# Moving the q and k projections within the hand-written schedule of a fused attention layer

## The chip, the cores and the metric

The kernel runs on one core of a Trainium2 chip. The metric is the device time of one launch in microseconds. The core has a matrix engine (TensorE, PE in the rows, with PEld for its weight loads), a vector engine (DVE), a scalar engine (ACT), GpSimd (POOL) and a queue for transfers (SP). Each engine works through its own list of instructions in order; semaphores tie the lists together.

## The reference

Three layers run over a batch of 8 with 256 channels and 512 tokens. Only the first is touched:

```
q  = LN_q((x + pos).T);  kv = LN_kv((ctx + pos).T)        # per batch: 512 x 256
Q, K, V = split16(q @ Wq), split16(kv @ Wk), split16(kv @ Wv)   # 16 heads of 16
c  = softmax(Q @ K.T / 4) @ V
r  = merge(c) @ Wo + q
out = (gelu(LN(r) @ W1 + b1) @ W2 + b2 + r).T
```

The second layer is self and cross attention of the result over 512 channels as tokens' features, the third a network with 2048 hidden features.

## The kernel before

`first_layer` runs the batches as a software pipeline. An iteration `i` of its outer loop (from -2 to 8) has 16 positions `p`. `STEPS[p]` is PE's order of work at a position, written out by hand; a tuple is a step, its second entry the batch relative to `i`, the rest the part. The bodies of ACT, DVE, SP and POOL hold the matching orders as `if p == ...` lines, some before and some after the second unit of the position.

Every position has two *units*, `E0 M0` and `E1 M1`, with filler steps behind each. `E` (`exp_scores`, L416) multiplies K by Q for two heads and a tile of 128 keys into the one buffer `escore`; ACT then takes the exponential into `pt` (`exponentials`, L584). `M` (`max_scores`, L428) computes the same scores the other way round for batch and unit nine positions ahead into the one buffer `mscore`; DVE takes the row maxima (`row_maximum`, L733), which are later laid beside Q as extra rows, so that the exponentials are of differences. The next `E` waits for the exponential before it (`exp_done`), the next `M` for the maximum before it (`max_done`).

The fillers: `q`, `k` (`project`, L499) are two halves of the channels (`m`) of two pieces each (`k`, a matmul over 128 input channels, in fp32, two rows in the profile); ACT copies a finished projection rounded to fp32r (`high_part`, L642), DVE subtracts it from the original (`low_part`, L761), and SP writes both to memory (`put`, L316) and, once q and k of a half are there, reads them back stacked by head (`stack`, L332). `tok` and `chan` are transpositions to tokens and back to channels: of x (0), the context (1) and h (2). After `tok` ACT copies (`keep_tokens`), DVE takes mean and variance (`normalise`, L741 to L746), POOL the inverse root, DVE scales (`apply`, L753); after `chan` ACT writes qnT, kvnT or hT (`to_channels`, L634). `m` transposes maxima, `pv` weighs the values (L445), `ctx` and `ctxT` turn the context (`divide_context`, L778 and L781, divides it by the sums on DVE), `y` is the output projection, `f1` and `f2` the network, with its gelu on ACT (L663, with a table load before and after) at position 8, and `network_out` (L795) on DVE behind each half of f2.

All results of fillers go to four PSUM banks in turn (`a_d`). `uses` lists them in the order of `STEPS`; the k-th use takes bank k mod 4 and `claim` makes PE wait until the use four before it has been read by the last engine that needs it: for q and k that is `low_part`, for ctx `divide_context`, for f2 `network_out`. Two groups of counters are shared: `high[m]` and `low[m]` count k first and then q.

Of the kernel before, what the change touches and what calls it, by code (L numbers as in the profile page):

```python
# [83 lines left out]
def first_layer(nc, sems, x, ctx_in, pos, ident_in, W, hid, *_):  # L84
# [5 lines left out]
    CT = C // P  # L90
# [30 lines left out]
    with ExitStack() as ctx:  # L121
# [3 lines left out]
        def sig(name, per, unit=1):  # L125
# [50 lines left out]
        qk_filled = [sig(f"qk_filled{m}", 2) for m in range(CT)]  # L176
# [49 lines left out]
        }  # L226
        PAIRED = ("ctxT", "tok", "chan")
        PIECED = ("pv", "v", "y", "q", "k", "f1", "f2")
# [1 line left out]
        def unit_of_exp(i, p, j):  # L230
            return i, 2 * p + j

        def unit_of_max(i, p, j):
            n = 2 * (p + LEAD) + j
            return (i, n) if n < UNITS else (i + 1, n - UNITS)
# [19 lines left out]
        read |= {("y", m): (r_done, m + 1) for m in range(CT)}  # L255
        read |= {("tok", s, u): (tok_raw[s], u + 1) for s in range(3) for u in range(2)}
        read |= {("chan", s, c): (chan_done[s], c + 1) for s in range(3) for c in range(CT)}
        read |= {(n, m): (low[m], "kq".index(n) + 1) for n in "qk" for m in range(CT)}
        read |= {("v", u): (v_done, u + 1) for u in range(2)}
        read |= {("f1", m): (f1_raw, m + 1) for m in range(FT)}  # L260
        read |= {("f2", m): (o_done, m + 1) for m in range(CT)}
# [21 lines left out]
        def _(sp):  # L283
# [20 lines left out]
            def fetch(b):  # L304
                if not there(b) or b == 0:
                    return
                for s, src in enumerate((x, ctx_in)):
                    tok_filled[s].need(sp, b - 1, 2)
                    sp.dma_start(xin[s][:], src[b].rearrange("(c p) t -> p c t", p=P)).then_inc(x_in[s].sem, 16)

            def put(b, s, m):
                if not there(b):
                    return
                low[m].need(sp, b, 2 - s)
                for part in range(2):
                    sp.dma_start((scratch_q, scratch_k)[s][b, part, m * P:(m + 1) * P, :],  # L316
                                 parts[s][:, part, m, :].bitcast(F32)).then_inc(parts_out[m].sem, 16)
# [32 lines left out]
                sp.dma_start(hid[b].rearrange("(c p) t -> p c t", p=P), outT[:]).then_inc(o_out.sem, 16)  # L350

            def body(i):
                put(i + 1, 0, 0)
                stack(i, 3)
                maxima(i, 1)
                stack(i + 1, 0)
                maxima(i, 2)
                fetch(i + 3)
                stack(i + 1, 1)
                maxima(i, 3)  # L360
                put(i + 1, 1, 1)
                put(i + 1, 0, 1)
                stack(i + 1, 2)
                maxima(i + 1, 0)
                store(i - 1)
                put(i + 2, 1, 0)

            for i in range(FIRST, LAST + 1):
                body(i)
# [36 lines left out]
        def _(pe_):  # L406
# [122 lines left out]
            def body(i):  # L529
                for p in range(POSITIONS):  # L530
                    for step in STEPS[p]:
                        if isinstance(step, str):
                            j = int(step[1])
                            if step[0] == "E":
                                exp_scores(*unit_of_exp(i, p, j))
                            else:
                                max_scores(*unit_of_max(i, p, j))
                            continue
                        name, b, numbers = step[0], i + step[1], step[2:]
                        if not there(b):  # L540
                            continue
                        if name == "m":
                            turn_maxima(b, *numbers)
                        elif name == "pv":
                            weigh_values(b, *numbers)
                        elif name == "ctx":
                            turn_context(b, *numbers)
                        elif name == "ctxT":
                            context_to_channels(b)
                        elif name == "y":  # L550
                            output(b, *numbers)
                        elif name == "tok":
                            turn_to_tokens(b, *numbers)
                        elif name == "chan":
                            turn_to_channels(b, *numbers)
                        elif name in "qk":
                            if b == 0 and numbers == (0, 0) and name == "k":
                                pe_.wait_ge(qkv_in.sem, 16 * QKV)
                            project(b, "qk".index(name), *numbers)
                        elif name == "v":  # L560
                            values(b, *numbers)
                        elif name == "f1":
                            up(b, *numbers)
                        else:
                            down(b, *numbers)
# [8 lines left out]
        def _(act):  # L574
# [62 lines left out]
            def high_part(b, s, m):  # L637
                if not there(b):
                    return
                parts_out[m].need(act, b - 1, 4)  # L640
                qk_filled[m].need(act, b, 2 - s)
                nc.scalar.activation(parts[s][:, 0, m, :], bank("qk"[s], b, m), ACT.Copy).then_inc(high[m].sem, 1)  # L642

            def values(b, u):
# [22 lines left out]
            def body(i):  # L667
                for p in range(POSITIONS):
# [7 lines left out]
                        context(i - 1)  # L676
                    if p == 4:
                        negative_maxima(i, 2)
                    if p == 6:
                        keep_up(i - 1, 0)  # L680
                    if p == 7:
# [3 lines left out]
                        gelu(i - 1)  # L685
                    if p == 12:
                        negative_maxima(i + 1, 0)
                    if p == 9:
                        high_part(i + 1, 1, 1)
                    if p == 13:  # L690
                        to_channels(i + 2, 1)
                    exponentials(*unit_of_exp(i, p, 1))
                    if p == 0:
                        keep_context(i - 1, 3)
# [11 lines left out]
                        keep_up(i - 1, 3)  # L706
                    if p == 8:
                        keep_context(i, 1)
                    if p == 9:
                        high_part(i + 1, 0, 1)  # L710
                    if p == 12:
                        keep_context(i, 2)
                    if p == 13:
                        to_channels(i + 2, 0)
                    if p == 14:
                        high_part(i + 2, 1, 0)
                    if p == 15:
                        high_part(i + 2, 0, 0)

            for i in range(FIRST, LAST + 1):  # L720
# [6 lines left out]
        def _(dve):  # L727
# [29 lines left out]
            def low_part(b, s, m):  # L757
                if not there(b):
                    return
                high[m].need(dve, b, 2 - s)  # L760
                nc.vector.tensor_tensor(parts[s][:, 1, m, :], bank("qk"[s], b, m), parts[s][:, 0, m, :].bitcast(F32),  # L761
                                        ALU.subtract).then_inc(low[m].sem, 1)

# [40 lines left out]
            def body(i):  # L804
                for p in range(POSITIONS):
# [3 lines left out]
                    if p == 4:  # L809
                        normalise(i - 1, 2)  # L810
                    if p == 5:
                        divide_context(i, 0)
                    if p == 6:
                        normalise(i + 2, 0)
                    if p == 7:
                        normalise(i + 2, 1)
                    if p == 9:
                        low_part(i + 1, 1, 1)
                    if p == 11:
                        network_out(i - 1, 0)  # L820
                    if p == 12:
                        network_out(i - 1, 1)
                    row_maximum(*unit_of_max(i, p, 1))
                    if p == 0:
                        low_maxima(i, 1)
# [4 lines left out]
                    if p == 4:  # L830
                        low_maxima(i, 2)
                        apply(i - 1, 2)
                    if p == 6:
                        apply(i + 2, 0)
                    if p == 7:
                        apply(i + 2, 1)
                    if p == 8:
                        low_maxima(i, 3)
                    if p == 9:
                        low_part(i + 1, 0, 1)  # L840
                        divide_context(i, 1)
                    if p == 12:
                        low_maxima(i + 1, 0)
                    if p == 13:
                        divide_context(i, 2)
                    if p == 14:
                        low_part(i + 2, 1, 0)
                    if p == 15:
                        low_part(i + 2, 0, 0)

            dve.wait_ge(consts_in.sem, 16 * CONSTS)
# [1119 lines left out]
```

## Time and profile before

| | us |
|---|---|
| median of 3 runs | 2076.1 (2075.23 to 2077.97) |
| the profiled execution: time | 2075.23 |
| its span | 2073.4 |
| PE busy in the span | 1848.8 (89%) |
| DVE busy | 1185.4 (57%) |
| ACT busy | 1050.9 (51%) |
| mean granted TensorE clock | 0.946 of full |

The first layer ends near 750 us. Busy shares are averages over three layers; what the change touches is read from the stretch of the first alone. In a timeline a row with xN stands for N instructions in succession, its start is that of the first, and a row of PE has a modelled end that can lie past the start of the next.

### The profile page before, as it was taken

How to read it: one execution, taken by the hardware profiler on the slowest of the kernel's cores; microseconds unless marked ns; L12 is line 12 of the kernel's file. 1: busy time of each engine (PE TensorE's matmuls, PEld its weight loads, DVE VectorE, ACT ScalarE, POOL GpSimd, SP SyncE). 2: the span in 40 equal slices, each digit the busy share in tenths (PEclk: the TensorE clock that was granted, in tenths of full speed). 3: DMA queues.
4: the chain of work that ended last, by engine and by line, in shares of the span. 5: the costliest groups of instructions: out<-in, count | busy, mean ns of one | idle time of the engine just before them, and what ended most of it. 6: DMA issues, size and time to landing. Idle time of an engine off the chain costs nothing. (4 is left out here: it accounts for less than half of the span.)

```text
span 2073.4 us, 32615 instructions
## 1 busy us (share of the span) xinstructions
PE 1848.8 (89%) x12032; PEld 1207.3 (58%) x12032; DVE 1185.4 (57%) x2735; ACT 1050.9 (51%) x2298; POOL 138.0 (7%) x95
## 2 busy tenths in 40 slices
PE   3779999999999864889999999999988749999999
PEld 2324344344443323657776776767656438999988
DVE  5667677676766311656767676766665536333332
ACT  1346666675665621546666666666665433111121
POOL 3010110110000000010001000000000000000000
PEclk7779999999999977799999999999999979999999
DMA  5222323222221008365545454455450333000000
GB/s 163 84 77 74 98 74 98 78 84 88 63 68 63 12 9 274 75 154 121 128 113 128 114 127 123 122 129 125 114 129 27 92 99 122 21 21 21 21 21 21
DMA packets 159374, 185.36 MB, mean 89 GB/s; under 512 B 25072, under 2 KB 115312, under 8 KB 159216
## 3 DMA queue, kind: packets, MB, share of 16 engines
q1 hardware_dynamic: 159216, 183.27, 32.5%
q8 instruction: 97, 1.59, 0.3%
q14 instruction: 61, 0.50, 0.1%
HBM read 119.78 MB, written 63.44 MB: 88 GB/s over the span
## 5 line engine op out<-in xcount | busy, mean ns | idle before, releaser
L733 DVE TENSOR_REDUCE a_mx<-a_mscore 128x2 f32<-128x1024 f32 x256 | 312.9, 1222 | 184.7 <-PE a_mscore L428 183.4
L1393 ACT ACTIVATE b_pr<-b_t,b_nmax 128x256 f32<-128x256 f32 x512 | 253.8, 499 | 182.5 <-DVE b_nmax L1503 182.5
L584 ACT ACTIVATE a_pt<-a_escore 128x1024 f32<-128x1024 f32 x256 | 262.5, 1025 | 163.4 <-PE a_escore L416 162.9
L1499 DVE TENSOR_TENSOR b_t<-b_score,b_mask 128x1024 f32<-128x1024 f32 x128 | 155.9, 1218 | 158.8 <-PE b_score L1281 158.8
L1503 DVE CUSTOM_DVE_ANT_0 b_t<-b_t,b_minus 128x256 f32<-128x256 f32 x512 | 196.7, 439 | 16.9
L1820 ACT ACTIVATE c_gT<-c_d,c_b 128x256 f32<-128x256 f32 x128 | 53.6, 470 | 264.2 <-PE c_d L1745 264.1
L1405 ACT ACTIVATE b_pt<-b_d 128x512 f32<-128x512 f32 x256 | 138.8, 591 | 75.9 <-PE b_d L1293 70.9
L1293 PE MATMUL b_d<-b_ident,b_pr 128*128 128x128 f32 x1024 | 142.4, 280 | 20.1 <-DVE b_cxT L1523 8.0
L416 PEld LDWEIGHTS a_escore<-a_qst,a_kst 50*128 50x128 f32 x512 | 49.6, 190 | 177.8 <-ACT a_pt L584 106.0
L416 PE MATMUL a_escore<-a_qst,a_kst 50*128 50x512 f32 x512 | 132.6, 514 | 22.7 <-ACT a_pt L584 22.5
L428 PE MATMUL a_mscore<-a_kst,a_qst 48*128 48x512 f32 x512 | 117.9, 454 | 36.1 <-DVE a_mx L733 26.5
L1745 PE MATMUL c_d<-c_ln_high,c_w_high 128*128 128x256 f32 x512 | 144.5, 282 | 4.1 <-DVE c_w_low L1870 4.1
L1745 PE MATMUL c_d<-c_ln_high,c_w_low 128*128 128x256 f32 x512 | 143.8, 281 | 0.0
L1745 PE MATMUL c_d<-c_ln_low,c_w_high 128*128 128x256 f32 x512 | 143.8, 281 | 0.0
L1855 DVE CAST c_g_high<-c_gT 128x512 fp32r<-128x512 f32 x64 | 38.8, 606 | 175.6 <-ACT c_gT L1820 175.6
L1293 PEld LDWEIGHTS b_d<-b_ident,b_pr 128*128 128x128 f32 x1024 | 118.0, 143 | 28.3 <-issue 9.5
L1281 PE MATMUL b_score<-b_kst,b_qst 96*128 96x256 f32 x512 | 114.2, 347 | 19.7 <-DMA b_kst<-b_k 19.2
L445 PE MATMUL a_d<-a_pt,a_vaug 128*32 128x512 f32 x1024 | 130.8, 632 | 0.0
L1219 PE MATMUL b_d<-b_lnT,b_wqkv 128*128 128x256 f32 x512 | 125.9, 402 | 3.5 <-ACT b_full L1355 1.9
L1227 PE MATMUL b_d<-b_wout,b_cxT 128*128 128x512 f32 x256 | 115.6, 605 | 6.3 <-ACT b_cxT L1383 5.2
L1219 PEld LDWEIGHTS b_d<-b_lnT,b_wqkv 128*128 128x128 f32 x512 | 99.8, 200 | 24.4 <-issue 4.5
L1307 PE MATMUL b_d<-b_pt,b_val 128*32 128x128 f32 x2048 | 84.2, 283 | 30.6 <-ACT b_lnT L1340 12.7
(137 smaller groups left out, 3252.2 us busy)
## 6 DMA issues: line engine op xcount, KB each, us to landing
b_qst<-b_q SPq DMA_DIRECT2D x96, 256.0 KB, 5.0
b_kst<-b_k SPq DMA_DIRECT2D x96, 256.0 KB, 7.1
b_q<-b_parts SPq DMA_DIRECT2D x64, 256.0 KB, 2.8
b_k<-b_parts SPq DMA_DIRECT2D x64, 256.0 KB, 2.8
a_qst<-a_q_parts SPq DMA_DIRECT2D x192, 64.0 KB, 2.2
a_kst<-a_k_parts SPq DMA_DIRECT2D x192, 64.0 KB, 2.2
a_k_parts<-a_kparts SPq DMA_DIRECT2D x32, 256.0 KB, 2.3
a_q_parts<-a_qparts SPq DMA_DIRECT2D x32, 256.0 KB, 2.4
```

What stands on the lines that cost most here:

```text
L416: mm = nc.tensor.matmul(escore[:, e, :], kst[rows, pair, k * P:(k + 1) * P], qst[rows, pair, :], start=True, stop=True)
L428: mm = nc.tensor.matmul(mscore[:, e, :], qst[rows, pair, q * P:(q + 1) * P], kst[rows, pair, :], start=True, stop=True)
L445: mm = nc.tensor.matmul(at[32 * j:32 * j + 32, :], vaug[:, k, GROUP * g + j, :], pt[:, (b * UNITS + pair * TT + k) % RING, e, :], start=(k ...
L584: nc.scalar.activation(pt[:, at % RING, :, :], escore[:], ACT.Exp, scale=SCALE).then_inc(exp_done.sem, 1)
L733: nc.vector.tensor_reduce(mx[:, q, 2 * pair:2 * pair + 2], mscore[:], AX_X, ALU.max).then_inc(max_done.sem, 1)
L1219: mm = nc.tensor.matmul(at[:, j * S:(j + 1) * S], w[:, k, m:m + P], src[:, k, :], start=(k == 0), stop=(k == KT - 1))
L1293: last = nc.tensor.transpose(at[:, j * P:(j + 1) * P], pr[:, u % 2, j, k * P:(k + 1) * P], ident[:])
L1393: last = nc.scalar.activation(pr[:, u % 2, j, :], t[:, u % 2, j, :], ACT.Exp, scale=-1.0, bias=nmax[:, u, j:j + 1], accum_out=esum[:, u, j ...
L1405: nc.scalar.activation(pt[:, u % 2, k, :], bank(("pt", a, u, k)), ACT.Copy).then_inc(pt_done[a].sem, 1)
L1499: nc.vector.tensor_tensor(t[:, u % 2], score[:, u % 2].rearrange("p x (y n) -> p (x y) n", y=2), mask[a][:, q, :].unsqueeze(1).broadcast_t ...
L1503: last = nc.vector.tensor_tensor_reduce(t[:, u % 2, j, :], t[:, u % 2, j, :], minus[a][:, q, :], -1.0, HUGE, ALU.add, ALU.min, accum_out=n ...
L1745: mm = nc.tensor.matmul(bank[:, j * S:(j + 1) * S], w1[w][:, k, m:m + P], lnp[v][:, k, :], start=(k == 0 and n == 0), stop=(k == KT - 1 an ...
```

## The change

It moves steps, and adds or drops none. q is now projected before k everywhere, and the counters `high[m]`, `low[m]`, and with them the order of `high_part`, `low_part` and `put`, count q first. For the second half of the channels q goes from position 9 to 5, k stays at 9, and f2 no longer starts at 9 but runs over 10, 11 and 13. For the first half q goes from 15 to 14, k from 14 to 15. The channel transposition of the context goes from 13 to 14. On DVE both normalisations of the coming batch start one position earlier, `divide_context(i, 0)` goes behind the second maximum of its position, and `network_out(i - 1, 1)` from 12 to 13. The core of the diff:

```
-            5: ["E0", "M0", ("ctx", 0, 0), ("tok", 2, 1), "E1", "M1", ("chan", -1, 2)],
+            5: ["E0", "M0", ("q", 1, 1, 0), ("q", 1, 1, 1), ("ctx", 0, 0), "E1", "M1", ("tok", 2, 1), ("chan", -1, 2)],
...
-            9: [("k", 1, 1, 0), ("k", 1, 1, 1), ("q", 1, 1, 0), "E0", "M0", ("q", 1, 1, 1), ("ctx", 0, 1), "E1", "M1", ("f2", -1, 0, 0)],
-            10: ["E0", "M0", ("f2", -1, 0, 1), ("f2", -1, 0, 2), "E1", "M1", ("f2", -1, 0, 3)],
-            11: ["E0", "M0", ("f2", -1, 1, 0), ("f2", -1, 1, 1), "E1", "M1", ("f2", -1, 1, 2), ("f2", -1, 1, 3)],
+            9: [("k", 1, 1, 0), ("k", 1, 1, 1), "E0", "M0", ("ctx", 0, 1), "E1", "M1"],
+            10: ["E0", "M0", ("f2", -1, 0, 0), ("f2", -1, 0, 1), "E1", "M1", ("f2", -1, 0, 2)],
+            11: ["E0", "M0", ("f2", -1, 0, 3), ("f2", -1, 1, 0), "E1", "M1", ("f2", -1, 1, 1)],
...
-            13: ["E0", "M0", ("chan", 2, 1), "E1", "M1", ("ctx", 0, 2), ("chan", 2, 0)],
-            14: ["E0", "M0", ("k", 2, 0, 0), "E1", "M1", ("k", 2, 0, 1)],
-            15: ["E0", "M0", ("q", 2, 0, 0), "E1", "M1", ("q", 2, 0, 1)],
+            13: ["E0", "M0", ("f2", -1, 1, 2), ("f2", -1, 1, 3), "E1", "M1", ("ctx", 0, 2), ("chan", 2, 0)],
+            14: ["E0", "M0", ("chan", 2, 1), "E1", "M1", ("q", 2, 0, 0), ("q", 2, 0, 1)],
+            15: ["E0", "M0", ("k", 2, 0, 0), ("k", 2, 0, 1), "E1", "M1"],
```

SP:

```
             def body(i):
-                put(i + 1, 0, 0)
+                put(i + 1, 1, 0)
                 stack(i, 3)
                 maxima(i, 1)
                 stack(i + 1, 0)
                 maxima(i, 2)
+                put(i + 1, 0, 1)
                 fetch(i + 3)
                 stack(i + 1, 1)
                 maxima(i, 3)
                 put(i + 1, 1, 1)
-                put(i + 1, 0, 1)
                 stack(i + 1, 2)
                 maxima(i + 1, 0)
                 store(i - 1)
-                put(i + 2, 1, 0)
+                put(i + 2, 0, 0)
```

ACT, ahead of the second exponential of a position: `high_part(i + 1, 0, 1)` comes to 5, `to_channels(i + 2, 1)` goes from 13 to 14, `high_part(i + 2, 1, 0)` comes to 15. Behind it: `high_part(i + 1, 1, 1)` at 8, behind `keep_context(i, 1)`, and `high_part(i + 2, 0, 0)` at 14. DVE between the two maxima of a position and behind the second:

```
                     if p == 5:
-                        divide_context(i, 0)
+                        normalise(i + 2, 0)
+                        low_part(i + 1, 0, 1)
                     if p == 6:
-                        normalise(i + 2, 0)
-                    if p == 7:
                         normalise(i + 2, 1)
...
-                    if p == 12:
+                    if p == 13:
                         network_out(i - 1, 1)
+                    if p == 15:
+                        low_part(i + 2, 1, 0)
                     row_maximum(*unit_of_max(i, p, 1))
...
+                    if p == 5:
+                        divide_context(i, 0)
+                        apply(i + 2, 0)
                     if p == 6:
-                        apply(i + 2, 0)
-                    if p == 7:
                         apply(i + 2, 1)
...
                     if p == 9:
-                        low_part(i + 1, 0, 1)
                         divide_context(i, 1)
...
                     if p == 14:
-                        low_part(i + 2, 1, 0)
-                    if p == 15:
                         low_part(i + 2, 0, 0)
```

## Rows read from the trace of the kernel before

**Rows 1.** Page, part 2: TensorE clock in forty slices of 51.8 us, in tenths.

```profile
PEclk7779999999999977799999999999999979999999
```

**Rows 2.** Groups by line, 0 to 760 us: busy us, mean ns, idle before and releaser.

```profile
L733 DVE TENSOR_REDUCE a_mx<-a_mscore 128x2 f32<-128x1024 f32 x256 | 312.9, 1222 | 184.7 <-PE a_mscore L428 183.4
...
L761 DVE TENSOR_TENSOR a_qparts<-a_d,a_qparts 128x512 fp32r<-128x512 f32 x16 | 11.0, 690 | 5.8 <-ACT a_qparts L642 5.0
```

**Rows 3.** Stretches, one per iteration 1 and 5: length; busy us, clock, DMA share.

```profile
167.40:248.80 81.40, 79.90 (x418) 34.53 (x417) 58.04 (x91) 53.68 (x68) 7.74 (x5) 1.00 0.28 86
...
493.10:574.40 81.30, 79.82 (x418) 34.52 (x416) 58.12 (x91) 53.68 (x69) 3.03 (x3) 1.00 0.24 73
```

**Rows 4.** Timeline of PE, iteration 2: start us, length us, instruction, idle before.

```profile
274.34 0.49 PE L416 MATMUL a_escore<-a_qst,a_kst 50*128 50x512 f32 x2
...
279.97 1.98 PE L515 MATMUL a_d<-a_hT,a_w 128*128 128x512 f32 x4 [0.68 <-ACT a_hT L634]
...
289.64 0.51 PE L416 MATMUL a_escore<-a_qst,a_kst 50*128 50x512 f32 x2
...
297.04 1.02 PE L499 MATMUL a_d<-a_qnT,a_wq 128*128 128x512 f32 x2
...
302.10 0.51 PE L416 MATMUL a_escore<-a_qst,a_kst 50*128 50x512 f32 x2 [0.16 <-ACT a_pt L584]
...
304.69 0.50 PE L416 MATMUL a_escore<-a_qst,a_kst 50*128 50x512 f32 x2
...
306.59 0.49 PE L416 MATMUL a_escore<-a_qst,a_kst 50*128 50x512 f32 x2
...
317.53 0.50 PE L416 MATMUL a_escore<-a_qst,a_kst 50*128 50x512 f32 x2
...
323.79 0.50 PE L416 MATMUL a_escore<-a_qst,a_kst 50*128 50x512 f32 x2 [0.46 <-ACT a_pt L584]
...
329.68 0.49 PE L416 MATMUL a_escore<-a_qst,a_kst 50*128 50x512 f32 x2
```

**Rows 5.** Timeline of DVE, iteration 2, around positions 5 and 6.

```profile
275.71 1.21 DVE L733 TENSOR_REDUCE a_mx<-a_mscore 128x2 f32<-128x1024 f32 x1
276.84 0.23 DVE L778 RECIPROCAL a_rsum<-a_d 128x16 f32<-128x16 f32 x1
...
280.48 1.40 DVE L741 BATCH_NORM_STATS2 a_stats<-a_tokn 128x6 f32<-128x256 f32 x4
...
282.80 1.22 DVE L733 TENSOR_REDUCE a_mx<-a_mscore 128x2 f32<-128x1024 f32 x1
```

**Rows 6.** Timeline of ACT, iteration 2, around positions 8, 9 and 13.

```profile
296.40 1.02 ACT L584 ACTIVATE a_pt<-a_escore 128x1024 f32<-128x1024 f32 x1
297.32 0.59 ACT L601 ACTIVATE a_ctxr<-a_d 128x512 f32<-128x512 f32 x1
...
321.35 1.47 ACT L634 ACTIVATE a_qnT<-a_d,a_shifts,a_gains 128x512 f32<-128x512 f32 x2
```

**Rows 7.** Timeline of PE, iteration 0, units that hold no filler.

```profile
111.74 0.49 PE L416 MATMUL a_escore<-a_qst,a_kst 50*128 50x512 f32 x2 [0.94 <-ACT a_pt L584]
...
113.63 0.51 PE L416 MATMUL a_escore<-a_qst,a_kst 50*128 50x512 f32 x2 [1.01 <-ACT a_pt L584]
```

**Rows 8.** A stretch of iteration 6 whose clock falls, columns as in rows 3.

```profile
644.00:647.40 3.40, 1.89 (x14) 1.09 (x12) 3.04 (x4) 2.05 (x2) 0.00 (x0) 0.94 0.44 164
```

**Rows 9.** Timeline of PE, iteration 0: value blocks at half and at full clock.

```profile
124.42 3.64 PE L445 MATMUL a_d<-a_pt,a_vaug 128*32 128x512 f32 x16
...
128.74 1.92 PE L445 MATMUL a_d<-a_pt,a_vaug 128*32 128x512 f32 x16
```

**Rows 10.** Timeline of all engines, iteration -1: PE's maxima scores.

```profile
45.78 0.80 PE L428 MATMUL a_mscore<-a_kst,a_qst 48*128 48x512 f32 x2 [2.65 <-DVE a_mx L733]
...
48.28 0.80 PE L428 MATMUL a_mscore<-a_kst,a_qst 48*128 48x512 f32 x2 [1.71 <-DVE a_mx L733]
...
53.80 0.50 PE L428 MATMUL a_mscore<-a_kst,a_qst 48*128 48x512 f32 x2
```

More of the change, by code:

```diff
@@ L257, in first_layer @@
         read |= {("chan", s, c): (chan_done[s], c + 1) for s in range(3) for c in range(CT)}
-        read |= {(n, m): (low[m], "kq".index(n) + 1) for n in "qk" for m in range(CT)}
+        read |= {(n, m): (low[m], "qk".index(n) + 1) for n in "qk" for m in range(CT)}
         read |= {("v", u): (v_done, u + 1) for u in range(2)}
@@ L313, in put @@
                     return
-                low[m].need(sp, b, 2 - s)
+                low[m].need(sp, b, s + 1)
                 for part in range(2):
@@ L352, in body @@
             def body(i):
-                put(i + 1, 0, 0)
+                put(i + 1, 1, 0)
                 stack(i, 3)
@@ L357, in body @@
                 maxima(i, 2)
+                put(i + 1, 0, 1)
                 fetch(i + 3)
@@ L361, in body @@
                 put(i + 1, 1, 1)
-                put(i + 1, 0, 1)
                 stack(i + 1, 2)
@@ L365, in body @@
                 store(i - 1)
-                put(i + 2, 1, 0)
+                put(i + 2, 0, 0)
             for i in range(FIRST, LAST + 1):
@@ L556, in body @@
                         elif name in "qk":
-                            if b == 0 and numbers == (0, 0) and name == "k":
+                            if b == 0 and numbers == (0, 0) and name == "q":
                                 pe_.wait_ge(qkv_in.sem, 16 * QKV)
@@ L640, in high_part @@
                 parts_out[m].need(act, b - 1, 4)
-                qk_filled[m].need(act, b, 2 - s)
+                qk_filled[m].need(act, b, s + 1)
                 nc.scalar.activation(parts[s][:, 0, m, :], bank("qk"[s], b, m), ACT.Copy).then_inc(high[m].sem, 1)
@@ L678, in body @@
                         negative_maxima(i, 2)
+                    if p == 5:
+                        high_part(i + 1, 0, 1)
                     if p == 6:
@@ L687, in body @@
                         negative_maxima(i + 1, 0)
-                    if p == 9:
-                        high_part(i + 1, 1, 1)
-                    if p == 13:
+                    if p == 14:
                         to_channels(i + 2, 1)
+                    if p == 15:
+                        high_part(i + 2, 1, 0)
                     exponentials(*unit_of_exp(i, p, 1))
@@ L708, in body @@
                         keep_context(i, 1)
-                    if p == 9:
-                        high_part(i + 1, 0, 1)
+                        high_part(i + 1, 1, 1)
                     if p == 12:
@@ L715, in body @@
                     if p == 14:
-                        high_part(i + 2, 1, 0)
-                    if p == 15:
                         high_part(i + 2, 0, 0)
@@ L759, in low_part @@
                     return
-                high[m].need(dve, b, 2 - s)
+                high[m].need(dve, b, s + 1)
                 nc.vector.tensor_tensor(parts[s][:, 1, m, :], bank("qk"[s], b, m), parts[s][:, 0, m, :].bitcast(F32),
@@ L820, in body @@
                         network_out(i - 1, 0)
-                    if p == 12:
+                    if p == 13:
                         network_out(i - 1, 1)
+                    if p == 15:
+                        low_part(i + 2, 1, 0)
                     row_maximum(*unit_of_max(i, p, 1))
@@ L832, in body @@
                         apply(i - 1, 2)
+                    if p == 5:
+                        divide_context(i, 0)
+                        apply(i + 2, 0)
                     if p == 6:
-                        apply(i + 2, 0)
-                    if p == 7:
                         apply(i + 2, 1)
@@ L846, in body @@
                     if p == 14:
-                        low_part(i + 2, 1, 0)
-                    if p == 15:
                         low_part(i + 2, 0, 0)
```

## The prediction

> **What bounds the kernel now.** I read the page first, for the slices: the change touches only the first layer, which ends near 750 us, and the TensorE clock there is at full speed from the fourth slice on, with dips before it and after [rows 1]. Then the busy time by stretch, one iteration of the batch loop each: iterations 1 to 5 take 81.3 to 81.65 us, with PE busy for 79.8 to 79.9, DVE for 58 and ACT for 54 [rows 3]. PE has hardly any idle time to give, so what counts is how its work lies among the waits. That is read from PE's timeline of one such iteration, laid beside those of DVE and ACT.
>
> Each position holds two "units". A unit is one E (scores for the exponentials), one M (scores for the maxima), and fillers. A unit with two pieces of fp32 projection takes 2.59 us (302.10 to 304.69) [rows 4]. A piece's row says 1.02 us, of which the last bit overlaps; I count 0.96, and so 0.67 for E and M. But E and M have one PSUM buffer each: the next E waits for ACT's exponential (1.02 us, [rows 6]), the next M for DVE's maximum (1.22 us, [rows 2]). So a unit never closes faster than some 1.7 to 1.9 us: the two from 110 to 114 us that hold no filler stand 1.89 apart, with 1.01 us of PE idle [rows 7]; a unit with one piece takes 1.90 (304.69 to 306.59) instead of 0.67 + 0.96 = 1.63. The sum of PE's work is unchanged by the edit. The time changes by the waits that go less the waits that come.
>
> **Waits that go, per steady iteration.** At position 5 the context transposition and at 6 the first f1 piece wait (0.68 us for hT, [rows 4]): the interval from the E of 5 to the E of 8 is 289.64 - 274.34 = 15.30 us. Positions 13 to 15 take 329.68 - 317.53 = 12.15 us, with an ACT wait of 0.46 before the E at 323.79 (the two qnT copies, 1.47 us, lie ahead of its exponential, [rows 6]) and a DVE wait at 15. Summed over the units (length less 0.67 and the fillers) about 3.2 us per iteration is waiting that the new order can remove.
>
> **Position 5.** Two q pieces come ahead of ctx: +1.92. On DVE, normalise(i+2, 0) and the low part of q (0.69 us, [rows 2]) now stand between the two maxima, and divide_context(i, 0) behind the second. The bank ring has four banks in order of use: with q inserted, the first channel transposition of h takes the bank that q leaves (read by DVE's low part), the second that of ctx (read by divide_context). DVE starts the first maximum at 275.71 [rows 5]; 1.14 later normalise, 2.0 to 2.3 long with its two drains (280.48 to 282.80, [rows 5]); low part to 279.5; second maximum to 280.6; division, 0.67, to 281.3. Before, that division was at 276.84 [rows 5] and hidden. PE would reach the two halves at 279.1 and 280.0, so it waits about 0.5 and then 1.25 us. The second half (0.5) ends at 281.8, the wait for hT is then covered by E and M, DVE catches up at 7 (the maxima alone), and the E of 8 comes 17.85 after the E of 5. Against 15.30 + 1.92 = 17.22 this is **+0.6**. Bounds: 0 if the bank waits only replace the hT wait, +1.8 if nothing of them is won back. The Trainium skill (Perfetto Trace Analysis, section "Matmuls") advises rotating independent matmul groups through PSUM banks so that emptying one overlaps the next group's matmuls; by that the ring would make these waits nothing, position 5 to 8 would cost 0, and the sum below would be 3 us less. No row of before shows which holds, since there the division came early.
>
> **Positions 8 to 10.** Now k, k, q (2.8 us) stand between the last pv of 8 and the E of 9. They hide the gelu on ACT: table load, gelu, table load, then the exponential of unit 8/1 only at 296.40, done at 297.42 [rows 6]. Without q, PE is at E at 297.04 [rows 4] and goes on at 297.48. What follows is nearly empty: E, M, ctx; E, M; with f2 gone. ACT has to do the context copy (0.59, [rows 6]) and the high part of k (the same shape, 0.6), which moved ahead of the exponential, so that exponential ends at 299.4 and the second E starts at 299.5, the next at 301.15; the low part of k on DVE delays M to 301.6. Counted from 297.04 that is 4.23 us (301.27 for the E). Before, the stretch to the E at 302.10 took 5.06 [rows 4], and three pieces (2.88) have left it: 2.18. Loss **+2.05**. Bounds: +1.3, if only three floors of some 1.7 from 297.04 are paid; +2.6, if each takes the 1.89 of [rows 7] behind the late exponential.
>
> **Position 11** has one f2 piece fewer: its second unit goes from 2.58 to 1.90, not to 1.62: **+0.3**. Position 13 takes the pair into a unit that had one transposition.
>
> **Positions 13 to 15.** 2.58 (E, M, f2, f2), 2.25 (ctx, chan), 1.97 (chan; 0.27 of wait, since exponential and both channel copies queue on ACT), 2.58 (q, q), 2.58 (k, k), then a unit without filler whose next E waits for an exponential that is behind the high part of k, and whose next M waits for low part and maximum: 2.2 with both. Together 14.2, against 12.15 + 1.92 = 14.07: **+0.1**. Bounds -0.7 and +1.0 (the two waits of the last unit, half a microsecond each way).
>
> So 0.6 + 2.05 + 0.3 + 0.1 = 3.05 per steady iteration, five of them: **+15.2**; bounds by the ends above, 5 x 0.9 and 5 x 5.7.
>
> **The other iterations.** Iteration 6 has no chan, q and k for a batch to come, and no bank wait at 5: +0.85 there, -0.6 at 9, +0.1 for the rest: +0.4. Iteration 0 has no f1, f2: q from 9 saves 1.1, the DVE-bound stretch 5 to 8 takes the low part's 0.6, and without f2 to fill 13 the crowded pairs cost 1.2: +0.7. The ramp before it gains: chan of x now goes first, 0.5; normalise of context is done ahead of the maxima instead of between them, where it made M wait 2.65 us (against 1.3 to 1.7 elsewhere), 1.7 for its two halves; one q piece leaves the M gap of 5.52 us (48.28 to 53.80), 1.5 at half clock [rows 10]; and positions 14, 15 lose 1.8 as above. Sum -1.9, bounds -4 and 0. Iterations 7 and 8: a pair moves from 11 to 13 in units of equal floor, nothing. SP's queue: each put still has its 2 issues, q's now ahead of fetch and of the stack needed four positions later; hidden. POOL only follows the normalisations earlier.
>
> **The clock.** In the thin stretch from 297.04 to 301.3 PE would be busy for about half the time. From 644.0 to 647.4, after a stretch already thin, PE was busy 1.89 of 3.40 us and the clock fell at its end (0.94) to 1.2 GHz [rows 8]. A block of pv takes 3.64 us at that level and 1.92 at full [rows 9]: 1.7 for one dense block. I take it in two of the five iterations: +3.4; bounds none, and twice that in all five, 17. The Trainium skill says the same of the default (TensorE: Matmul & The Clock Gate, section "What's actually happening": the throttled state is the default, and activity releases it); by that rule the new holes are a cost beyond their own length, and the trace agrees, with the fall at 647.4.
>
> **Sum.** 15.2 + 0.4 + 0.7 - 1.9 + 3.4 = 17.8, on the 2075.2 of the profiled execution (span 2073.4), which is 0.9 below the median: 2093.
>
> **Rivals.** (A) As summed, 2093; its own range 2085 to 2101. Chance 0.60.
> (B) The clock falls in every steady iteration and for long: 14.4 + 17 = 31, 2107. For it: the same pattern recurs each 84 us. Against it: positions 9 and 13 to 15 have waits before too, and the five iterations stand at full clock throughout [rows 3]. Chance 0.12.
> (C) The bank waits at 5 are not as long (division needs only the second maximum) and 9 costs its floors alone: 1.3 + 0.3 + 0.1 = 1.7 per iteration, no falls: 8.5 - 0.8 = +8, 2083. Chance 0.08. (E) No difference, the waits only change places: 2075, chance 0.08.
> (D) Faster, by one mechanism: the loops of E with ACT and of M with DVE stop setting the length of any unit, since the denser units at 5, 14 and 15 let ACT and DVE get ahead; the old 3.2 us of waits go and no new ones come. An iteration is then PE's work alone, 81.3 - 3.2 = 78.1, and the sum -16 - 0.8: 2058; with half of the gain 2066. It decides from the point where the new waits stay under 3 us per iteration. For it: 3.2 us of waits are there to go. Against it: with one buffer each, neither engine can get ahead of PE, and the fillerless units show the floor [rows 7]. Chance 0.12.
>
> A change of 0.2%, 4 us, is about what these runs can tell from none. Faster D 0.12; same 0.08; slower 0.80. The range 2078 to 2107 takes in A, C and the near half of B.
>
> **What will show it.** In the profile after: steady iterations of 84 to 85 us; PE idle before E (released by ACT) at 9 and 10 of 0.4, 0.9, 1.0 us; the first channel transpositions of position 5 waiting on DVE's low part and then on a_ctxt; no wait for hT at 6; short f2 row pairs at 13; dips of the clock inside the steady stretch. It is wrong if the iterations stay at or under 81.3, if the exponential of 8/1 is ready when PE comes, or if the clock stays high (then 2089) or falls in every iteration.

## The result, and the profile after

The changed kernel takes 2109.3 us (median of 4 runs, 2104.38 to 2113.11) where the kernel before took 2077.0: ratio 1.0166, 95% interval 1.0149 to 1.0182. The ratio is taken over all 21 runs of the new kernel, which lie between 2104.38 and 2114.85, so it is a little above that of the two medians. The kernel is slower, as forecast, but by 34 us in the spans (2107.6 against 2073.4) where 18 were forecast, and just outside the range of 2078 to 2107. All readings below, the counts of clock changes too, come from one profiled execution of each kernel; this one took 2109.36 us.

First the page of the kernel after, part 2, the line that answers to [rows 1]. The dips inside the steady stretch are too short to show in slices of 53 us:

```profile
PEclk8779999999999987799999999999999889999999
```

They do show by iteration. Five stretches, iterations 1 to 5 (from the transposition of the maxima at position 0 to the next), with the columns of [rows 3]:

```profile
167.20:254.90 87.70, 82.52 (x419) 35.01 (x418) 57.96 (x91) 54.12 (x68) 7.70 (x5) 0.96 0.26 80
254.90:344.45 89.55, 84.25 (x419) 35.72 (x417) 58.11 (x91) 54.25 (x68) 7.69 (x5) 0.94 0.25 78
344.45:432.30 87.85, 82.60 (x419) 35.01 (x418) 57.94 (x91) 54.21 (x68) 7.71 (x5) 0.96 0.26 80
432.30:522.20 89.90, 84.55 (x418) 35.70 (x417) 58.05 (x91) 54.23 (x68) 7.69 (x5) 0.94 0.25 78
522.20:609.90 87.70, 82.45 (x418) 35.05 (x416) 57.95 (x91) 54.09 (x68) 3.03 (x3) 0.96 0.22 68
```

Together 442.7 us, before 407.0: +35.7, so the whole loss lies here. PE (TensorE) is "busier" by 2.6 to 4.7 us per iteration with the same work, and its clock is 0.94 to 0.96 of full where it was 1.00 throughout. The rest nearly cancels: the ramp up to iteration 0 0.1 less, iteration 0 0.1 less, iteration 6 1.4 more, the rest of the layer 0.9 less, the two other layers 1.8 less. (The layer's last store is issued at 775 us in the kernel before, not near 750, and at 811 in the kernel after. Nothing here hangs on the difference.)

Now PE's timeline of iteration 2, positions 5 and 6, which answer to the first rows of [rows 4]:

```profile
282.72 1.98 PE L499 MATMUL a_d<-a_qnT,a_wq 128*128 128x512 f32 x4
284.54 0.60 PE L454 MATMUL a_d<-a_ident,a_ctxr 128*128 128x128 f32 x4
...
287.38 0.63 PE L492 MATMUL a_d<-a_ident,a_tokn 128*128 128x128 f32 x4 [0.55 <-DVE a_qparts L760]
289.09 0.66 PE L492 MATMUL a_d<-a_ident,a_tokn 128*128 128x128 f32 x4 [1.07 <-DVE a_ctxt L780]
...
290.69 3.26 PE L515 MATMUL a_d<-a_hT,a_w 128*128 128x512 f32 x4
293.87 0.50 PE L416 MATMUL a_escore<-a_qst,a_kst 50*128 50x512 f32 x2
```

Both bank waits are there, 0.55 and 1.07 us, released by DVE's low part and by its division, and the wait for hT is gone. Then the first pair of f1 has a row of 3.26 us where a full-speed pair has 1.98. DVE of the same stretch shows why the two banks come free late; compare [rows 5], where the division followed the first maximum:

```profile
283.43 1.20 DVE L732 TENSOR_REDUCE a_mx<-a_mscore 128x2 f32<-128x1024 f32 x1
284.57 1.38 DVE L740 BATCH_NORM_STATS2 a_stats<-a_tokn 128x6 f32<-128x256 f32 x4
...
286.56 0.68 DVE L760 TENSOR_TENSOR a_qparts<-a_d,a_qparts 128x512 fp32r<-128x512 f32 x1
287.16 1.21 DVE L732 TENSOR_REDUCE a_mx<-a_mscore 128x2 f32<-128x1024 f32 x1
288.29 0.25 DVE L777 RECIPROCAL a_rsum<-a_d 128x16 f32<-128x16 f32 x1
```

Positions 8 to 10 and the last unit of 15, on PE again:

```profile
309.44 0.50 PE L416 MATMUL a_escore<-a_qst,a_kst 50*128 50x512 f32 x2 [0.28 <-ACT a_pt L584]
...
311.40 0.50 PE L416 MATMUL a_escore<-a_qst,a_kst 50*128 50x512 f32 x2 [0.64 <-ACT a_pt L584]
...
313.08 0.50 PE L416 MATMUL a_escore<-a_qst,a_kst 50*128 50x512 f32 x2 [0.94 <-ACT a_pt L584]
313.46 0.55 PE L428 MATMUL a_mscore<-a_kst,a_qst 48*128 48x512 f32 x2
313.94 3.57 PE L523 MATMUL a_d<-a_gT,a_w 128*128 128x512 f32 x4
317.44 0.50 PE L416 MATMUL a_escore<-a_qst,a_kst 50*128 50x512 f32 x2
...
343.16 0.49 PE L416 MATMUL a_escore<-a_qst,a_kst 50*128 50x512 f32 x2 [1.09 <-ACT a_pt L584]
344.01 0.51 PE L428 MATMUL a_mscore<-a_kst,a_qst 48*128 48x512 f32 x2 [0.36 <-DVE a_mx L732]
344.45 1.01 PE L435 MATMUL a_d<-a_ident,a_mx 128*4 128x128 f32 x4
```

The idle times of 0.28, 0.64 and 0.94 us mark a "hole" at 9: a stretch in which PE has little to do between waits. Behind it a pair of f2 takes 3.57 us. The hole at 15 is shorter; behind it the transposition of the maxima takes 1.01 us instead of 0.60. Stretches cut at these edges give the granted clock itself, the first number behind the POOL column (hole, what follows; hole, what follows):

```profile
309.40:313.40 4.00, 2.38 (x14) 1.20 (x14) 3.04 (x4) 2.97 (x4) 0.00 (x0) 1.00 0.14 50
313.40:317.40 4.00, 4.00 (x8) 1.36 (x6) 1.80 (x4) 1.02 (x1) 0.00 (x0) 0.57 0.22 87
341.30:344.40 3.10, 1.65 (x9) 0.70 (x8) 1.91 (x3) 2.16 (x3) 0.00 (x0) 1.00 0.62 236
344.40:347.80 3.40, 3.40 (x18) 0.94 (x20) 1.23 (x1) 0.96 (x2) 0.00 (x0) 0.51 0.76 203
```

A mean of 0.57 or 0.51 over the second stretch of a pair says that nearly all of it ran at the lower of TensorE's two levels, 1.2 instead of 2.4 GHz. Below, a "fall" is one such passage.

The transpositions of the maxima stand at four fixed places of an iteration (positions 0, 4, 8, 12), so they are a ruler for it. Iteration 2 against the kernel before (iterations 3 to 5, which agree), and against the passage of each quarter without a fall of the clock:

| quarter | before | after, iteration 2 | without a fall | moved into it | loss without a fall |
|---|---|---|---|---|---|
| 0 to 4 | 20.6 | 22.3 | 20.6 | 0 | 0 |
| 4 to 8 | 20.9 | 25.1 | 23.5 | +1.92 (q) | 0.7 |
| 8 to 12 | 22.0 | 22.1 | 20.4 | -3.84 (q, f2) | 2.2 |
| 12 to 0 | 17.8 | 20.0 | 20.0 | +1.92 (f2) | 0.3 |

(All in us. 23.5 is iteration 1 of the kernel after, and 20.0 its iteration 2. The quarters 0 to 4 and 8 to 12 have a fall in all five iterations of the kernel after, so their 20.6 and 20.4 come from the experiments: fill9, iteration 2, and fill1, iteration 1.) So the order costs 3.2 us per iteration, 16 us in all. The other 19.7 us of the 35.7 are 12 falls of the clock, 1.64 us each: five behind position 9, five at the start of an iteration, two at position 6. The table's own differences say the same price: 22.3 less 20.6 at the start, 22.1 less 20.4 at 9, 25.1 less 23.5 at 6. A thirteenth fall, at the start of iteration 6, is in that iteration's 1.4 us.

### The profile page after: what moved, and what is told of

It reads as the page before. It is cut to its first block and busy times, and to the rows that moved or that the text cites. A ratio compares the mean times of both kernels' runs of the same rounds, so it can differ in the third digit from the quotient of the medians.

```text
span 2107.6 us, 32615 instructions
## 1 busy us (share of the span) xinstructions
PE 1866.5 (89%) x12032; PEld 1211.1 (57%) x12032; DVE 1185.9 (56%) x2735; ACT 1053.9 (50%) x2298; POOL 137.7 (7%) x95
## 5 line engine op out<-in xcount | busy, mean ns | idle before, releaser
L445 PE MATMUL a_d<-a_pt,a_vaug 128*32 128x512 f32 x1024 | 136.8, 657 | 0.0
```

Source lines behind the costliest of these rows:

```text
L445: mm = nc.tensor.matmul(at[32 * j:32 * j + 32, :], vaug[:, k, GROUP * g + j, :], pt[:, (b * UNITS + pair * TT + k) % RING, e, :], start=(k ...
```

## The experiments

Five ran to tell the two causes apart by filling the holes or shifting them, three undo one part of the change each, three try to better the kernel before. `fill` is a discarded fp32 matmul of weights into the bank that PE claims next anyway; the real work overwrites it. All else is computed as before.

**fill9.** Behind both units of position 9 (edit against the new order):

```
+            9: [..., "E0", "M0", ("ctx", 0, 1), ("fill", -1, "f2", 0), "E1", "M1", ("fill", -1, "f2", 0)],
+            def fill(name, b, *rest):
+                at = claim(pe_, name, b, *rest)
+                nc.tensor.matmul(at, w1[:, 0, 0:P], w2[:, 0:2, :], start=True, stop=True)
```

> The new order, with one discarded fp32 matmul (two rows, 0.96 us of PE at full clock) added behind each unit of position 9, into the bank of the f2 that follows. Theory H (the thin units at 9 lower the clock, and the dense ones behind them then run at 1.2 GHz, 1.7 us lost each time): the fall near 313 us of iteration 2 and its likes in the five steady iterations are gone, the added 1.9 us of work lies in waits that are there anyway but for 0.2, so 1.5 less per iteration: 6 to 9 us less than the new order, 2101 to 2104 against 2109. Rival O (order alone: the falls are a by-product of time lost otherwise): the added work costs 0 to 2 us per iteration and nothing comes back, 2109 to 2119.

Measured 2091.45 us, ratio to the kernel before 1.0095 (1.0072 to 1.0118). By ratios that is 0.7%, some 15 us, *faster* than the new order with 1.9 us more work for PE per iteration: twice what theory H asked for. PE's timeline of position 9 in iteration 2:

```profile
305.02 0.50 PE L416 MATMUL a_escore<-a_qst,a_kst 50*128 50x512 f32 x2 [0.28 <-ACT a_pt L591]
...
306.19 1.02 PE L514 MATMUL a_d<-a_w 128*128 128x512 f32 x2
307.14 0.50 PE L416 MATMUL a_escore<-a_qst,a_kst 50*128 50x512 f32 x2
...
307.81 1.12 PE L514 MATMUL a_d<-a_w 128*128 128x512 f32 x2
308.87 0.50 PE L416 MATMUL a_escore<-a_qst,a_kst 50*128 50x512 f32 x2
...
309.64 1.98 PE L527 MATMUL a_d<-a_gT,a_w 128*128 128x512 f32 x4
```

The fills lie where PE was idle, and the pair of f2 is back at 1.98. The surprise is at the other hole. These are its stretches in the same kernel:

```profile
305.00:309.00 4.00, 3.98 (x18) 1.72 (x18) 2.90 (x3) 2.95 (x4) 0.00 (x0) 1.00 0.14 52
...
336.00:339.00 3.00, 1.55 (x10) 0.66 (x8) 2.15 (x3) 2.16 (x3) 0.00 (x0) 1.00 0.62 231
339.00:342.40 3.40, 3.40 (x30) 1.00 (x32) 1.56 (x2) 1.44 (x2) 0.00 (x0) 1.00 0.49 136
```

PE is busy for 1.55 of 3.00 us in the hole at 15, as thin as the 1.65 of 3.10 above, and the clock stays. Of the 12 falls 2 are left, one at the start of iteration 1 and one at position 6 of iteration 3. Iterations 1 to 5 take 15.1 us less than in the new order: 10 x 1.64 back from the clock, less 1.4 that the fills add.

**fill9_15.** A third fill behind the last unit of 15 (`("fill", 1, "m", 1)`).

> As fill9, and one more discarded matmul behind the last unit of position 15, into the bank of the maxima that follow. Theory H: the falls at the start of iterations (255, 344, 432, 520 us) are gone too, 1.7 each in five or six iterations: another 8 to 10 less, 2091 to 2096. If the clock wants more than one such piece in the hole, some falls stay and it is 2096 to 2102. Rival O: 2110 to 2122.

Measured 2092.16, ratio 1.0091 (1.0069 to 1.0114): no different from fill9. The time is inside the 2091 to 2096 expected, but not for the reason given: the expectation took the falls at the start of iterations for independent of position 9, and in fill9 four of the five had gone already. Here the fifth is gone too, and there are two at position 6 (iterations 1 and 4) instead of one.

**fill15.** That third fill alone.

> The new order with one discarded fp32 matmul behind the last unit of position 15 only. In the new order the clock falls at position 9 and again at the start of the next iteration in all five steady iterations; with position 9 filled both were gone. If the second fall comes of the thin unit at 15: it goes here, the one at 9 stays, 1.5 us less in five iterations, 2100 to 2102 where the new order takes 2108 to 2109. If it comes only of the fall at 9, whatever stands in the hole: it stays, 2108 to 2110.

Measured 2105.81, ratio 1.0148 (1.0135 to 1.0161), 4 us above what was expected if the fall goes. All five falls at the start of iterations are gone and the five at 9 stay, so the hole at 15 is needed for the former. Position 6 has three instead of two, so 8 falls are left. Iterations 1 to 5 take 6.1 us less than in the new order, but iteration 6 takes 2.4 us more (83.7 against 81.3).

**fill1.** One fill where PE is dense, at position 1.

> The new order with one discarded matmul added in a dense unit, at position 1, where PE has no wait to lose it in: 0.96 us more work per batch, and nothing put into the holes at 9 and 15. Taken as pure work: +7.7, 2115. The falls at 9 should stay in every steady iteration if that hole is long enough whatever comes before. If the fall at the start of an iteration depends on when the hole at 15 comes and not on the hole alone, some of the five go or stay by iteration: 2107 to 2117; if the hole alone decides, all five stay.

Measured 2115.57, ratio 1.0187 (1.0172 to 1.0203). Both holes are as in the new order, but iteration 1 passes position 9 without a fall (20.4 us for the quarter from 8 to 12, the others 22.1) and iteration 2 starts without one. The hole at 9 of iteration 1 is as thin as those that bring a fall: PE is busy for 2.27 of the thinnest 4.0 us there, for 2.21 in iteration 3 of the same kernel and for 2.48 in iteration 1 of the new order, both with a fall. So the expectation that the hole at 9 always brings a fall missed once in five; 8 falls in all, the two at 6 gone as well.

**fill9_1.** Position 9 filled and position 1 too.

> Position 9 filled and the same discarded matmul at position 1. Against position 9 filled alone: +7.7 by work, 2099. There no fall stood at the start of an iteration though the thin unit at 15 is the same as in the new order. If the time at which the hole comes decides, shifting it brings one or two such falls back, 2100 to 2104. If that fall needs the one at 9 ahead of it, none comes back.

Measured 2098.06, ratio 1.0108 (1.0094 to 1.0122). Besides the fall at the start of iteration 1, which fill9 has too, there is one at the start of iteration 5, with no fall at 9 ahead of it. The hole and what follows:

```profile
510.70:513.90 3.20, 1.75 (x9) 0.70 (x8) 2.00 (x3) 2.16 (x3) 0.00 (x0) 1.00 0.63 241
513.90:517.30 3.40, 3.40 (x22) 0.76 (x20) 1.22 (x1) 0.96 (x2) 0.00 (x0) 0.66 0.59 174
```

So this fall doesn't need the one at 9. Nor is this hole thinner than the others. In the thinnest 3.1 us of the hole at 15, PE is busy for 1.65 to 1.68 us ahead of each iteration from 1 to 6, in fill9_1, in fill9 and in the new order; a fall follows two of the six holes in fill9_1, one in fill9 and all six in the new order. The same short hole brings a fall in one iteration and not in the next. What PE did in the hole is the same; what differs by design is the moment at which it comes, since fill1 and fill9_1 only shift it. In which way the moment matters the runs leave open.

**undo_f2.** f2 back at positions 9 to 11, network_out at 12:

```
-            9: [..., "E0", "M0", ("ctx", 0, 1), "E1", "M1"],
+            9: [..., "E0", "M0", ("ctx", 0, 1), "E1", "M1", ("f2", -1, 0, 0)],
...
-            13: ["E0", "M0", ("f2", -1, 1, 2), ("f2", -1, 1, 3), "E1", ...
+            13: ["E0", "M0", "E1", ...
```

> The new order with f2 back at positions 9 to 11 and network_out at 12. By the unit floors: 9/1 1.68 to 1.90, 11/1 1.76 to 2.58, 13/0 2.58 to 1.8, +0.3 per iteration. Theory H: with a piece behind 9/1 the fall there mostly goes, -1.7; together 2100 to 2105. If the empty unit 13/0 brings a fall in its place: 2110. Rival O: 2109 to 2111.

Measured 2094.47, ratio 1.0100 (1.0077 to 1.0123). That is over 5 us below what was expected. One real piece in the hole at 9 does as much as two discarded ones: 2 falls are left, both at position 6, and the five at the start of iterations 1 to 5 went with those at 9.

**undo_1315.** chan, k and q of the first half back at 13 to 15.

> The new order with chan, k and q of the first half back at 13, 14, 15, one piece per unit. Theory H: 14.35 us of positions 13 to 15 become 14.1, and no thin last unit, so no fall at the start of an iteration: 2 us less in each of six iterations, 1 more in iteration 0: 2094 to 2099. Rival O: 0.3 per iteration, 2106 to 2108.

Measured 2099.79, ratio 1.0131 (1.0107 to 1.0155). No thin unit at 15, no fall at the start of an iteration; five at 9, two at 6. The time is within 1 us of the range expected, 2094 to 2099.

**undo_q.** q of the second half back at 9, DVE at 5 to 7 as before:

```
-            5: ["E0", "M0", ("q", 1, 1, 0), ("q", 1, 1, 1), ("ctx", 0, 0), "E1", ...
+            5: ["E0", "M0", ("ctx", 0, 0), ("tok", 2, 1), "E1", ...
-            9: [("k", 1, 1, 0), ("k", 1, 1, 1), "E0", "M0", ("ctx", 0, 1), "E1", "M1"],
+            9: [("k", 1, 1, 0), ("k", 1, 1, 1), ("q", 1, 1, 0), "E0", "M0", ("q", 1, 1, 1), ("ctx", 0, 1), "E1", "M1"],
```

> The new order with q of the second half back at position 9 (k, k, q ahead of E0, one q behind it), and normalise, low part and division on DVE at 5 to 7 as before. By the units: position 4 to 8 back to 20.9 us from 23.5 (1.92 of it work that moves to 9), so 0.7 less; 9 to 10 4.84 us with 1.92 more work in it against 4.1, 1.2 less; and no falls at 5 and 9, 2.4 less per iteration on average, with those at the start of iterations perhaps gone too, 1.7. Five iterations: 21 to 29 us less, 2079 to 2087. If order alone counts: 2099.

Measured 2092.4, ratio 1.0087 (1.0072 to 1.0102), 5 us above the top of what was expected. The steady iterations came out as reckoned, 82.8 us without a fall (the two steps of the expectation, taken from the 84.5 of the table, give 84.5 - 0.7 - 1.2 = 82.6), and there are no falls at 6 and 9, but three at the start of iterations stay (1, 2 and 4).

Laid side by side, iterations 1 to 5 of the kernel before, the new order and all its variants:

| kernel | iterations 1 to 5, us | falls in them | less 1.65 us each |
|---|---|---|---|
| before | 407.0 | 0 | 407.0 |
| after | 442.7 | 12 | 422.9 |
| fill15 | 436.6 | 8 | 423.4 |
| undo_1315 | 434.6 | 7 | 423.0 |
| undo_f2 | 426.4 | 2 | 423.1 |
| fill9 | 427.6 | 2 | 424.3 |
| fill9_15 | 427.7 | 2 | 424.4 |
| fill9_1 | 432.0 | 2 | 428.7 |
| fill1 | 440.8 | 8 | 427.6 |
| undo_q | 419.6 | 3 | 414.7 |

Four of them (after, fill15, undo_1315 and undo_f2) agree within 0.5 us once the falls are taken off; the fills that find no full hole add what they weigh. Of the 16 us of order 8 come with the move of q and its DVE work; neither of the other two parts gives anything back when it alone is undone, so the other 8 us are not traced to one part.

**cand.** On the kernel before, to take out its wait of 0.68 us for hT [rows 4]:

```
-            5: ["E0", "M0", ("ctx", 0, 0), ("tok", 2, 1), "E1", "M1", ("chan", -1, 2)],
+            5: ["E0", "M0", ("ctx", 0, 0), ("chan", -1, 2), "E1", "M1", ("tok", 2, 1)],
```

and ACT's `keep_tokens(i + 2, 1)` from behind the second exponential of 5 to between those of 6.

> The kernel before with the channel transpositions of h ahead of E1 of position 5 and the token transposition of the context behind it, and ACT's token copies put off to position 6. The wait for hT at 6 (0.68 us, 0.87 with what is around it) goes in the iterations 1 to 6, nothing new waits: 5 us less than before (0.25%). If the token copies or the longer ACT queue at 5 delay an exponential instead, 0 to 2 us less.

Measured 2075.65, ratio 1.0002 (0.9993 to 1.0011): nothing. PE's timeline of iteration 2:

```profile
277.58 0.50 PE L428 MATMUL a_mscore<-a_kst,a_qst 48*128 48x512 f32 x2
278.01 1.98 PE L515 MATMUL a_d<-a_hT,a_w 128*128 128x512 f32 x4
...
287.87 0.50 PE L416 MATMUL a_escore<-a_qst,a_kst 50*128 50x512 f32 x2
288.51 0.49 PE L428 MATMUL a_mscore<-a_kst,a_qst 48*128 48x512 f32 x2
```

The wait for hT is gone, but at position 8 M follows E by 0.64 us, not by the usual 0.34. DVE of the same stretch shows that it now sets the pace:

```profile
287.23 1.22 DVE L733 TENSOR_REDUCE a_mx<-a_mscore 128x2 f32<-128x1024 f32 x1
288.45 1.38 DVE L753 TENSOR_SCALAR a_tokn<-a_tokn,a_mv,a_rstd 128x256 f32<-128x256 f32 x4
289.75 1.22 DVE L733 TENSOR_REDUCE a_mx<-a_mscore 128x2 f32<-128x1024 f32 x1
```

The quarter from 4 to 8 went from 20.9 to 20.5 us in four of the five iterations (20.8 in the one shown), half of what was reckoned; the normalisations between the maxima of 6 and 7 took the rest. Iterations 1 to 5 together are 1.3 us shorter (405.7 against 407.0), too little to show in the medians.

**lowk.** On the kernel before, the low part of k of the first half from ahead of the maxima of position 15 to between them:

```
+                    if p == 15:
+                        low_part(i + 2, 1, 0)
                     row_maximum(*unit_of_max(i, p, 1))
...
-                    if p == 14:
-                        low_part(i + 2, 1, 0)
```

> The kernel before with only the low part of k between the maxima of position 15. The two edits together gave 0.36%, the first alone nothing. If they add up, this alone gives 0.3%, 6 us (0.4 us per steady iteration as the M at 15 no longer waits, and 2 to 3 us in the iterations -1 and 0). If it needs the other one, 0 to 0.1%.

Measured 2069.83, ratio 0.9967 (0.9955 to 0.9978). 0.4 us per steady iteration, as reckoned; the larger part is in iteration 0. That iteration in the kernel before, then in lowk:

```profile
82.60:167.40 84.80, 68.85 (x318) 28.95 (x317) 51.87 (x72) 44.10 (x55) 6.69 (x4) 0.78 0.25 76
```

```profile
83.20:161.80 78.60, 62.02 (x319) 26.24 (x318) 51.88 (x72) 43.63 (x54) 6.70 (x4) 0.87 0.25 82
```

It starts no earlier and ends 5.6 us earlier, at a mean clock of 0.87 against 0.78. One DVE instruction moved by a unit doesn't explain that by its length (0.69 us). The higher clock goes with it; that the moved instruction brought it about is read from one execution of each kernel and not tested further.

**cand2.** Both edits together.

> As cand, and the low part of k of the first half taken between the two maxima of position 15 instead of ahead of them: the second M of 15 no longer waits for DVE (0.26 us of idle, 0.35 by the unit). Another 1.5 to 2.5 us: 6.5 to 7.5 less than before (0.35%). If the later low part delays the put and so the stacked rows, no more than cand or less.

Measured 2067.87, ratio 0.9964 (0.9951 to 0.9977): the fastest of all, and no further from lowk than the intervals allow, so that cand adds nothing that can be told from noise here either.

## Why the prediction was wrong, point by point

- **What bounds the kernel**: right. PE's work per iteration is the same, and the waits and the clock make the difference.
- **Position 5**: right. 0.5 and 1.25 us of bank waits forecast, 0.55 and 1.07 found, the wait for hT gone as said; +0.6 forecast, +0.7 in the quarter at full clock. By the advice of the Trainium skill (Perfetto Trace Analysis, section "Matmuls") on rotating through PSUM banks these waits would have been nothing. The measured 0.55 and 1.07 us decide against that here, where the reader, DVE, gets to the banks only behind a normalisation and a maximum in its own list.
- **Positions 8 to 11**: right. Idle times of 0.4, 0.9 and 1.0 forecast, 0.28, 0.64 and 0.94 found; 2.05 + 0.3 forecast, 2.2 found.
- **Positions 13 to 15**: right within 0.2 (0.1 forecast, 0.3 found). Both waits of the last unit, before the next E and the next M, stand in the rows with 1.09 and 0.36 us.
- The order's sum per steady iteration: 3.05 forecast, 3.2 measured. The 84 to 85 us named for an iteration is what one without a fall takes (84.5), but none of the five is without one: they take 87.7 to 89.9.
- **The ramp and iteration 0**: wrong in the parts, 1.0 us in the sum (-1.2 forecast, -0.2 found). The ramp's gain of 1.9 was 0.1: the first transposition of the maxima came 2.4 us earlier (63.78 against 66.13), the next at the same time. Iteration 0 cost nothing instead of 0.7. Iteration 6 cost 1.4 instead of 0.4, with a fall of the clock in it, and the parts for which nothing was forecast, the rest of the layer and the two other layers, came out 2.7 shorter. That these misses and the 0.8 on the order cancel to 0.1 is luck.
- **The clock**: the step that failed. "I take it in two of the five iterations: +3.4." The price of a fall was right, 1.7 forecast and 1.64 found. Their number was not 2 but 12. No row of before gave the 2. Behind position 9 the clock fell in five of five; the hole at 15 wasn't thought of as one that could bring a fall, though the prediction has its waits, and five more came behind it; and two came behind the bank waits of 5, which stand in the prediction as well. 12 x 1.64 = 19.7 instead of 3.4 is 16.3 us, and 2093 and 16.3 is 2109. The prediction had named a fall in every iteration as a sign of being wrong. The bank waits of 5 are alike in all five iterations (PE busy for 1.77 or 1.78 of the thinnest 3.4 us), and why they brought a fall in only two of them stays open, as for the hole at 15.
- **Rival B** named the mechanism, a fall in every steady iteration, and with 17 us nearly its price, by a longer fall at one place where there were short ones at three. It had 0.12. The argument against it, that the kernel before has waits at 9 and 13 to 15 too and never falls, was a bad one: from position 8 to the end of each of the five iterations those waits leave PE busy for at least 2.94 of any 3.4 us, and even the thinnest 3.4 us of all, at positions 5 and 6 of iteration 3 (from 358.4 us), have 2.71. The row that spoke was the only one of a hole like the new ones, the 1.89 us busy out of 3.40 ahead of the fall in [rows 8].
- The Trainium skill's sentence that the throttled state is the default and activity releases it (TensorE: Matmul & The Clock Gate, section "What's actually happening") points the right way. The runs agree: two discarded matmuls per iteration in the hole at 9 made the kernel 15 us faster.
- **Rivals C, D and E** fell: the waits at 5 and at 9 are as long as forecast, and the time is 26 us and more above all three.

## What to carry to other kernels

Work out a reordered schedule unit by unit from the floors of its loops; it came out within 0.2 us per iteration here. Then look at each hole that the new order opens, the short ones too, and ask what the matrix engine's clock does in the dense part behind it. In this kernel the three holes (at 5, at 9, at 15) cost their own length and, where the clock fell behind them, 1.6 us more. Such a fall is found by rows of the same instruction that differ in length, and tested by putting discarded work into the hole.

## What the runs showed of the hardware that was not expected

- The clock fell behind stretches in which PE was never idle for longer than 1.1 us at a time: 2.38 us busy of 4.00 at position 9, 1.65 of 3.10 at 15.
- Whether a short hole brings a fall is not settled by the hole: the one at 15, 1.65 to 1.68 us busy of 3.10 each time, was followed by a fall ahead of all six iterations in the new order, of one in fill9 and of two in fill9_1. A change elsewhere that only shifts the time, such as the fill at position 1, moved falls between iterations.
- So a small edit can come with a larger change of the clock: with one VectorE instruction moved, lowk gained 0.4 us per steady iteration and 6 us in iteration 0, where the mean clock was 0.87 instead of 0.78.
